# Transformer block on 8 cores: split-bf16 feed-forward products replaced by float32 ones, with another order of loads, statistics and attention work

**Profiler page.** One profiled execution on the slowest core, in us unless ns is written; L12 is line 12 of the kernel. 1 busy time (PEld: TensorE's weight loads), 2 busy tenths in 40 slices (PEclk: granted clock), 3 DMA queues, 4 the chain that ended last, 5 costly groups with the idle time before them and its releaser, 6 DMA issues.

```text
span 2044.1 us, 19794 instructions; the slowest of 8 cores (2009.5 to 2044.1 us)
## 1 busy us (share of the span) xinstructions
PE 1602.8 (78%) x8032; PEld 977.8 (48%) x8032; DVE 626.0 (31%) x859; ACT 213.3 (10%) x286; POOL 49.6 (2%) x47
## 2 busy tenths in 40 slices
PE   3301987887887988789789798889789798779898
PEld 0100425875332435788333333778333343678543
DVE  2311643220132832321031734231031644331021
ACT  0111011110000010110100001111010001111010
POOL 0000000000001000000001000000001000000002
PEclk9655978996898997986889897887799897898799
DMA  8466102004213110200410310200420310200312
GB/s 253 107 158 172 56 0 83 1 1 136 71 42 101 66 40 0 83 1 27 180 43 24 141 42 0 83 1 1 166 71 33 144 42 0 83 1 1 124 43 81
DMA packets 100016, 138.13 MB, mean 68 GB/s; under 512 B 2596, under 2 KB 72488, under 8 KB 99704
## 3 DMA queue, kind: packets, MB, share of 16 engines
q1 hardware_dynamic: 96168, 121.99, 19.0%
q0 software_dynamic: 3760, 14.88, 1.9%
HBM read 115.89 MB, written 20.97 MB: 67 GB/s over the span
## 4 chain that ended last, share of the span: by engine, by line
PE 70%; DVE 9%; DMA 9%; issue 4%; ACT 4%; SPq 2%; DVEq 1%; POOLq 0%; ACTq 0%; POOL 0%
PE psA L177 34%; PE psB L177 27%; PE psS L177 8%; DMA wslot<-w_wo 2%; DMA wslot<-hl_wr_l 2%; DVE pbuf L177 2%; SPq L177 2%; DMA scr<-w_wkf 2%; DVE lbuf L177 2%; DMA scr<-w_wvf 2%; DVEq L177 1%; ACT pbuf L177 1%; DVE lrow L177 1%; DVE xnbuf L177 1%; DVE xmix L177 1%
## 5 line engine op out<-in xcount | busy, mean ns | idle before, releaser
L177 PE MATMUL psA<-xnbuf,wslot 128*128 128x512 f32 x384 | 183.5, 628 | 137.6 <-ACT kbuf L177 126.7
L177 PE MATMUL psA<-xmix,wslot 128*128 128x512 bf16 x768 | 201.2, 426 | 84.2 <-DMA wslot<-hl_wr_l 55.5
L177 PE MATMUL psA<-asub,wslot 128*128 128x112 f32 (+1 forms) x1280 | 203.6, 326 | 77.1 <-DVE xnbuf L177 34.8
L177 PEld LDWEIGHTS psA<-asub,wslot 128*128 128x128 f32 x1280 | 193.7, 239 | 82.7 <-issue 82.7
L177 PE MATMUL psB<-asub,wslot 128*128 128x112 f32 (+1 forms) x1280 | 192.2, 315 | 0.0
L177 PEld LDWEIGHTS psA<-xnbuf,wslot 128*128 128x128 f32 x384 | 74.5, 200 | 235.4 <-issue 235.3
L177 PEld LDWEIGHTS psB<-asub,wslot 128*128 128x128 f32 x1280 | 186.5, 231 | 0.0
L177 PEld LDWEIGHTS psA<-xmix,wslot 128*128 128x128 bf16 x768 | 81.9, 108 | 197.3 <-issue 128.3
L177 PE MATMUL psB<-xmix,wslot 128*128 128x512 bf16 x768 | 171.0, 379 | 0.0
L177 PE MATMUL psB<-xnbuf,wslot 128*128 128x512 f32 (+1 forms) x384 | 127.3, 481 | 0.0
L177 PEld LDWEIGHTS psB<-xmix,wslot 128*128 128x128 bf16 x768 | 74.8, 98 | 93.1 <-issue 3.4
(11 more groups left out here) (89 smaller groups left out, 1309.2 us busy)
## 6 DMA issues: line engine op xcount, KB each, us to landing
wslot<-w_wq SPq DMA_DIRECT2D x8, 2048.0 KB, 19.3
wslot<-w_wo SPq DMA_DIRECT2D x8, 2048.0 KB, 11.8
wslot<-hl_wr_h SPq DMA_DIRECT2D x8, 1024.0 KB, 6.5
wslot<-hl_wr_l SPq DMA_DIRECT2D x8, 1024.0 KB, 8.8
wslot<-hl_wkf_h SPq DMA_DIRECT2D x8, 1024.0 KB, 8.4
wslot<-hl_wkf_l SPq DMA_DIRECT2D x8, 1024.0 KB, 15.4
wslot<-hl_wvf_h SPq DMA_DIRECT2D x8, 1024.0 KB, 5.5
wslot<-hl_wvf_l SPq DMA_DIRECT2D x8, 1024.0 KB, 8.4
```

The costliest lines, as they stand in the source:

```text
L177: inst = getattr(eng, attr)(*a, **kw)
```

**Starting point.**

| | value |
|---|---|
| median time | 2056.71 us |
| profiled execution, its own time | 2045.66 us |
| its span (slowest core, 5) | 2044.1 us |
| spans of the 8 cores | 2009.5 to 2044.1 us |
| TensorE matmul busy | 1602.8 us (78%), 8032 records |
| VectorE / ScalarE / GpSimd busy | 626.0 / 213.3 / 49.6 us |
| mean granted TensorE clock, core 5 | 0.851 |
| DMA | 138.13 MB |
| chain of waits, by engine | TensorE 70%, VectorE 9%, DMA 9%, issue 4%, ScalarE 4% |

**Reference program.**

```python
# x: (4, 4096, 1024) float32; 16 heads of 64, 4 key/value heads
xn = layernorm(x)                                  # over the last axis
q, k, v = xn @ wq.T, xn @ wk.T, xn @ wv.T          # 1024, 256, 256 columns
q, k = rmsnorm(q), rmsnorm(k)                      # per head
# causal attention over the last 17 positions, with ALiBi bias
attn = softmax(q k^T / 8 + bias) @ v @ wo.T
prev = xn shifted by one position
xr = mu_r * xn + (1 - mu_r) * prev
xk = mu_k * xn + (1 - mu_k) * prev
ffn = sigmoid(xr @ W_r.T) * (square(relu(xk @ W_k.T)) @ W_v.T)
out = x + attn + ffn
```

**Modification.** The diff does the following.

- The feed-forward products take float32 operands: 8 matmuls a chunk instead of 24. The split of the weights in the first tile, the bf16 copies in DRAM and the split of the inputs go. The mix of xn with its shifted copy is computed as (xn - prev) * mu + prev, the difference in one operation over all chunks.
- Weight halves take the three slots in strict turn, at other places of the program: the second half of wq after the V projection, both halves of wo during and after the Q projection, the second half of wr right after attention, that of wvf after the K product.
- The V projection stands after the K projection instead of inside the first attention step.
- In an attention step, the PV product and output projection of the subtile before come between the first operation of the softmax and the rest of it.
- The squares of x and the statistics of the next tile stand after the V product instead of between K and V, and before V's last two chunks. They use psA, psB and psPV instead of psS.
- The store of y is one DMA of 2 MB per tile from SyncE instead of two of 1 MB from GpSimd; the load of the next x is on SyncE too.

```diff
-            def emit_mix(idx, mu_, mu1m_, dstbf, extra_t=None):
...
+            s_v.inc(V.tensor_tensor(xm3, xncur, xnprev, op=ALU.subtract))
             for ci in range(NCH):
-                emit_mix(ci, mur, mur1m, xmixbf, extra_t=VMM_LAST)
+                last = V.scalar_tensor_tensor(
+                    xmix[:, 512 * ci: 512 * ci + 512],
+                    xmix[:, 512 * ci: 512 * ci + 512], mur[:, ci:ci + 1],
+                    xnbuf[:, TT * ci + HALO - 1: TT * ci + TT - 1],
+                    op0=ALU.mult, op1=ALU.add)
...
-            if tt == 0:
-                emit_prep("wr", scr, (s_t.h, STATS_T))
-                emit_prep("wkf", scr, None)
-                emit_prep("wvf", scr, None)
...
+            wslot_free[wkvidx % 3] = (s_t.h, s_t.n)
+            wq_info[1] = load_weight_half(wq3, 1)
...
-                wslot_free[wqi] = (s_t.h, s_t.n)
-            wr_info = [load_weight_half_hl("wr", 0, 1), None]
+                wslot_free[wqi % 3] = (s_t.h, s_t.n)
+                if half == 0:
+                    wo_info = [load_weight_half(wo3, 0)]
+                else:
+                    wo_info.append(load_weight_half(wo3, 1))
+            wr_info = [load_weight_half(wr3, 0), None]
...
                 msk, qk_t = emit_qk(ss, qoff, qlen, kw)
+                stt_v = emit_softmax1(msk, qk_t, qlen, kw)
                 if prev is not None:
-                    emit_pv(*prev)
-                pnorm_v = emit_softmax(msk, qk_t, qlen, kw, first_sub=(ss == 0))
-                if ss == 0:
-                    emit_vproj()
-                    wo_info = [load_weight_half(wo3, 0, 0), load_weight_half(wo3, 1, 2)]
-                if prev is not None:
-                    emit_oproj(*prev)
+                    emit_pv_oproj(*prev)
+                pnorm_v = emit_softmax2(qlen, kw, stt_v)
                 emit_transposes(pnorm_v, qlen, kw)
...
-            wkf_info = [load_weight_half_hl("wkf", 0, 0), load_weight_half_hl("wkf", 1, 2)]
+            wr_info[1] = load_weight_half(wr3, 1)
...
-                    for ci in range(NCH):
-                        whc = wbf[:, 512 * ci + 128 * (co % 4):
-                                  512 * ci + 128 * (co % 4) + 128]
-                        wlc = wbf[:, 4096 + 512 * ci + 128 * (co % 4):
-                                  4096 + 512 * ci + 128 * (co % 4) + 128]
-                        rh = rhsbf[:, 512 * ci: 512 * ci + 512]
-                        rl = rhsbf[:, 4096 + 512 * ci: 4096 + 512 * ci + 512]
-                        for lhs, rhs_ in ((whc, rh), (wlc, rh), (whc, rl)):
-                            last = T.matmul(ps[0:128, 0:512], lhs, rhs_,
-                                            start=(k == 0), stop=(k == np_ - 1))
-                            k += 1
...
-            ffn_phase_hl([wr_info[0], wr_info[0]], xmixbf, r_evac, co0=2, co1=4)
-            wslot_free[wr_info[0][0]] = (s_t.h, s_t.n)
-            wr_info[1] = load_weight_half_hl("wr", 1, 1)
-            ffn_phase_hl([None, wr_info[1]], xmixbf, r_evac, co0=4)
+            ffn_phase(wr_info, xmix, r_evac, co0=2)
...
+            wkf_info = [load_weight_half(wkf3, 0), load_weight_half(wkf3, 1)]
...
-            ffn_phase_hl(wkf_info, scrbf, k_evac)
+            ffn_phase(wkf_info, scr, k_evac, stride=TT)
             KMM_LAST = s_t.n
-            if tt + 1 < NT:
-                emit_x2(first=False)
...
+            wvf_info = [load_weight_half(wvf3, 0), load_weight_half(wvf3, 1)]
...
-            ffn_phase_hl(wvf_info, xmixbf, v_evac, mid_cb=stats_cb, mid_at=6)
+            ffn_phase(wvf_info, xmix, v_evac)
...
+            SY.wait_ge(s_g.h, s_g.n)
+            s_y.inc(SY.dma_start(
+                out=yout3[:, :, TILE * tt: TILE * tt + TILE],
+                in_=xnbuf.rearrange("p (c t) -> p c t", t=TT)[:, :, HALO:TT]), 16)
```

More of the change, by code:

```diff
@@ L282, in build_program @@
         V.memset(ones1[:, :], 1.0)
[L283 to L290, removed]
+        s_v.inc(V.memset(invD[:, :], 1.0 / float(D)))
         INIT_V = s_v.n
@@ L301, in build_program, with wslot_view, load_weight_half @@
         yout3 = yout.rearrange("(c p) t -> p c t", p=128)
+        wload_idx = [0]
         wslot_free = [None, None, None]
-        def wslot_view(sl):
+        def wslot_view(idx):
+            sl = idx % 3
             return wslot[:, 4096 * sl: 4096 * (sl + 1)]
-        def load_weight_half(src3, half, sl, kvpair=False):
+        def load_weight_half(src3, half, kvpair=False):
+            idx = wload_idx[0]
+            sl = idx % 3
             if wslot_free[sl] is not None:
@@ L311, in load_weight_half @@
                 SY.wait_ge(sem, cnt)
-            dst = wslot_view(sl)
+            dst = wslot_view(idx)
             if kvpair:
@@ L323, in load_weight_half @@
                     in_=src3[:, :, 512 * half: 512 * (half + 1)]), 16)
[L324 to L389, removed]
+            wload_idx[0] += 1
@@ L393, in build_program @@
+            return (idx, s_ws[sl].n)
+        wkv_info = load_weight_half(None, 0, kvpair=True)
+        wq_info = [load_weight_half(wq3, 0), None]
         bank_free = {"A": None, "B": None}
@@ L453, in build_program @@
-            if tt == 0:
-                emit_ln_stats()
-            STATS_T = LNS["STATS_T"]
+                s_x.inc(SY.dma_start(
+                    out=xbuf.rearrange("p (c t) -> p c t", t=TT),
+                    in_=xin3[:, :, 0:TT]), 16)
+                X_READY = s_x.n
+            V.wait_ge(s_x.h, X_READY)
+            if tt == 0:
+                V.wait_ge(s_c.h, CONST_W)
+            if KMM_LAST is not None:
+                V.wait_ge(s_t.h, KMM_LAST)
+            s_v.inc(V.tensor_tensor(scr[:, 0:NCH * TT], xbuf[:, 0:NCH * TT],
+                                    xbuf[:, 0:NCH * TT], op=ALU.mult))
@@ new lines, in build_program @@
+            XSQ_V = s_v.n
+            T.wait_ge(s_x.h, X_READY)
+            T.wait_ge(s_v.h, INIT_V)
+            if PSPV_GATE is not None:
+                T.wait_ge(PSPV_GATE[0], PSPV_GATE[1])
+            mm_gate("A")
+            for ci in range(NCH):
+                T.matmul(psA[0:1, 0:512], invD[:, 0:1],
+                         xbuf[:, TT * ci: TT * ci + 512],
+                         start=(ci == 0), stop=(ci == NCH - 1))
+            for ci in range(NCH):
+                T.matmul(psPV[0:1, 0:16], invD[:, 0:1],
+                         xbuf[:, TT * ci + 512: TT * ci + TT],
+                         start=(ci == 0), stop=(ci == NCH - 1))
@@ new lines, in build_program @@
+            T.wait_ge(s_v.h, XSQ_V)
+            mm_gate("B")
+            for ci in range(NCH):
+                T.matmul(psB[0:1, 0:512], invD[:, 0:1],
+                         scr[:, TT * ci: TT * ci + 512],
+                         start=(ci == 0), stop=(ci == NCH - 1))
+            for ci in range(NCH):
+                inst = T.matmul(psPV[0:1, 512:528], invD[:, 0:1],
+                                scr[:, TT * ci + 512: TT * ci + TT],
+                                start=(ci == 0), stop=(ci == NCH - 1))
@@ L456, in build_program @@
+            s_t.inc(inst)
+            STATS_T = s_t.n
             r0 = lrow[0:1, 0:TT]
@@ L460, in build_program @@
             V.wait_ge(s_t.h, STATS_T)
-            V.tensor_copy(r0, psS[0:1, 0:TT])
-            s_v.inc(V.tensor_copy(r1, psS[0:1, 1024:1024 + TT]))
+            V.tensor_copy(lrow[0:1, 0:512], psA[0:1, 0:512])
+            V.tensor_copy(lrow[0:1, 512:TT], psPV[0:1, 0:16])
+            V.tensor_copy(lrow[0:1, TT:TT + 512], psB[0:1, 0:512])
+            s_v.inc(V.tensor_copy(lrow[0:1, TT + 512:2 * TT], psPV[0:1, 512:528]))
+            bank_free["A"] = (s_v.h, s_v.n)
+            bank_free["B"] = (s_v.h, s_v.n)
+            psPV_rows_done = (s_v.h, s_v.n)
             V.tensor_tensor(r2, r0, r0, op=ALU.mult)
@@ L473, in build_program @@
             T.wait_ge(s_v.h, LNROWS_V)
+            if PSS_GATE is not None:
+                T.wait_ge(PSS_GATE[0], PSS_GATE[1])
             T.matmul(psS[:, 0:512], ones1[0:1, :], r3[0:1, 0:512], start=True, stop=True)
@@ L481, in build_program @@
             V.wait_ge(s_t.h, LNB_T)
+            if tt > 0:
+                V.wait_ge(s_y.h, 16 * tt)
             xn_chunk_v = []
             for ci in range(NCH):
[L484 to L487, removed]
                 xs = xbuf[:, TT * ci: TT * ci + TT]
@@ L521, in build_program @@
                     bank_free[bank] = (s_s.h, s_s.n)
-            VPROJ_V = [None]
-            def emit_vproj():
-                for g, (goff, glen) in enumerate(VGROUPS):
-                    bank = "A" if (g % 2 == 0) else "B"
-                    ps = psA if bank == "A" else psB
-                    mm_gate(bank)
-                    for ci in range(NCH):
-                        lhs = xnbuf[:, TT * ci + goff: TT * ci + goff + glen]
-                        last = T.matmul(ps[0:glen, 0:256], lhs,
-                                        wkv_v[:, 512 * ci + 256: 512 * ci + 512],
```

(161 more changed lines are left out.)

114 lines of the change are left out of this document (25 added, 89 removed).

**After the run.** The edit cost 4.6% of the run time.

The kernel after the change takes 2154.12 us (median); the kernel before, timed again beside it, 2058.46 us. The ratio is 1.0456 (95% interval 1.0433 to 1.0479): slower by 94 us. Some executions of every kernel had one die at a lower granted clock and were longer; the medians include them, the ratios and the times given for the experiments do not, and without them the kernel after took 2150.6 to 2154.2 us.

A forecast was written before the change was run, and what follows sets the result against it. TensorE was taken to bound the kernel, busy 1602.8 of 2044.1 us. Terms 162 - 127 - 58 - 22 + 50 + 27 + 24 gave +56, lowered to +51 for unsure last terms: 2108 us, range 2062 to 2150.

The forecast's parts named there:

- the attention steps: In 16 attention steps, evictions before the softmax's reduce and multiply idle TensorE, which restarts at half clock: 3 us each, +50 us.
- The feed-forward products: 96 output chunks go from 24 bf16 matmuls in 5.18 us to 8 float32 ones in 6.87 us: +162 us.
- The split of the weights: The splitting that held back ScalarE's copy of the first K product for 126.7 us goes: -127 us.
- lump of 24 us: First half of w_wr landing after its first use, and y stored in one piece at the end: +24 us, estimated.
- The waits for w_wr: Second half of w_wr asked for earlier, removing waits of 55.5 us and some half clock after them: -58 us.
- the squares of x: They no longer stand between K and V, where they cost 23.4 us and slow clock afterwards: -22 us.
- The V projection: It no longer fills the first softmax of each tile, leaving about 6.5 us a tile uncovered: +27 us.
- The way to end not slower: Attention steps cost nothing more, a long full-clock TensorE run repaying the gap: about 2036 us; no separate chance given.

**Why the prediction missed, and what made the kernel slower.**

The forecast was 2108 us, within 2062 to 2150, slower; the kernel took 2154.12 us against 2058.46 us. The direction was right; the size, 51 us, was about half of the 94 that came, because one term, the attention steps, was less than half its real size.

In what follows a chunk is one block of 128 output features, and an attention step has four kinds of TensorE work: QK (queries times keys), the transposes of the softmax, PV (softmax times V, for the subtile before) and that subtile's output projection, eight chunks of 128-row matmuls.

**The main cause.** Two things made the kernel slower, and together they outweigh some 220 us of gains: the float32 form of the feed-forward products and the new order of work inside the attention steps. With bf16 products alone put back (the low parts left out, operands read with a stride) the kernel took 2002.8 to 2004.6 us, 145 us less. With the attention orders alone put back it took 2027.4 to 2028.7 us, 121 us less, and was faster than the kernel before the change (ratio 0.9868). So without the new order the change would have been a gain, float32 products and all.

**The feed-forward products, forecast +162 us: right.** A chunk took 5.18 us as 24 bf16 matmuls and 6.87 us as 8 float32 ones. That is 216 ns for a bf16 matmul and 859 ns for a float32 one, a factor of 3.98. The Trainium skill, "FP8 and Floating Point Precision", section "TensorE Precision Notes", says that true float32 makes four passes through the array; the traces agree. Three bf16 products are therefore cheaper than one of float32. The rows of before had both durations, and with bf16 products back no wait took the gain away: 145 us measured, and an estimated 22 more without the stride of that run.

**The split of the weights, forecast -127 us: right, but a load order was missed.** The split and its wait of 126.7 us are gone. Up to the end of the first Q projection the kernel gained 95.0 us, with a V projection of 18.2 us now inside that stretch. Corrected for it and for the start of the statistics at 39.3 us instead of 24.2 us, 128 us are gained. Those 15 us of delay come from asking for x behind the first weights: with x first the kernel took 2136.3 to 2138.6 us, 14 us less. The diff had this and the forecast did not name it. Its lump of 24 us, for a late first half of w_wr and the store of y in one piece, covered the 15 by luck: TensorE waited 1.6 us for w_wr in all, and the stretch behind the last matmul grew by 1.5 us.

**The waits for w_wr, forecast -58 us, and for the squares of x, -22 us: right, a little small.** No run put these back alone; what they were worth is read from the stages. The six R chunks behind attention should cost 24 x 1.69 = 40.6 us more by their float32 form, and took 26.0 us less: 67 us gained. The K and V products should cost 64 x 1.69 = 108.2 us more, and took 34.9 + 46.8 = 81.7 us more: 26 us gained.

**The V projection, forecast +27 us: right in number, partly by luck.** Attention and V projection together cost 149 us more; 121 us of that are the orders, which leaves 28. The forecast counted the idle time that V no longer fills. It left out that QK, the transposes and PV behind the unfilled gap run at the half clock, and that TensorE no longer waits for w_wo, 22.9 us in all before. The two pull in opposite directions: with V put back inside the first softmax, and half of w_wo still loaded early, the kernel gained 38 us, to 1991.7 and 1993.0 us.

**The attention steps, forecast +50 us: measured 121 us.** This is the step that failed. It was said that TensorE would idle 5.7 us before the transposes instead of 3.73 us inside the projection, which is what the trace shows (5.69), and would restart at the half clock, at some 3 us a step. A step measured 37.15 us against 29.94, 7.2 us more. Two things were missing from the 3 us.

- The half clock was priced too low. The gap itself is 2.0 us longer, which leaves 1 us of the 3 for the clock. Before, the half clock stood over two projection chunks, dense matmuls of 128 rows, and the granted clock was back at 1.00 after 6.6 us. In its new place it stood over the transposes, QK and PV: these took 3.22, 6.42 and 5.35 us, 15.7 us at a granted clock of 0.50 to 0.53, against 1.70, 3.38 and 1.75 us before, while the projection got only 3.1 us of it back. With the softmax's steps alone put back ahead of the evictions, transposes and QK took 1.70 and 3.37 us again and the kernel 2060.3 to 2063.9 us, 88 us less. The longer gap is not the reason: in the same place one of 11.05 us was followed by 15.3 us of half clock, hardly different.
- The order of the 16 PV matmuls was not noticed in the diff. Before, neighbours wrote the lower and the upper 64 partitions of PSUM in turn; after, eight write the lower half and then eight the upper. At the full clock that is 1.75 against 2.95 us, at the half clock 3.25 against some 5.5. An estimate from the 859 ns of a float32 matmul of 512 columns gives 16 x 859 x 112 / 512 = 3.0 us for 16 of 112 columns one after the other: that is the order of after, and in the order of before neighbours must overlap. The Trainium skill, "TensorE: Matmul & The Clock Gate", Part 3 on packing small matmuls, states that matmuls at different tile positions of the array can run concurrently, and that the column position follows from the partition at which the output starts; the traces agree. With this order alone put back the kernel took 2142.1 to 2142.7 us, only about 10 us less, since the projection behind PV then began earlier, still at the half clock; on top of the softmax's order it was worth 33 us.

With these figures the sum comes out. The three gains are 128, 67 and 26 us, the losses 162, 121, 28 and 15, and 1.5 at the end: +106.5, against 106.9 between the two profiled spans.

**The way to end not slower.** It was said that the long run of TensorE at the full clock during the projection might give back what the gap takes. It gives back a part: the projections' 112-column matmuls are busy 250.5 us instead of 280.5. That is 30 us, against 131 us more in transposes, QK and PV (58.8 + 106.8 + 94.9 = 260.5 us busy against 31.5 + 62.8 + 35.4 = 129.7). So it does not carry the result.

**What to carry to other kernels.**

When a gap moves, price what runs after it, not only the gap: a few microseconds of waiting were followed by 6.6 us of half clock over two projection chunks in one place, and by 15.7 us of it over transposes, QK and PV in the other. Here the unavoidable gap did least harm in front of dense full-height matmuls. Read small loops in a diff for which PSUM partitions neighbouring matmuls write. A filler that keeps TensorE going through the softmax can be worth more than the idle time that it fills, since it also hands the next work a full clock: the V projection took 27 us out of the idle time in front of the transposes (44.2 to 17.1 us, now in front of V's own chunks), and the kernel gained 38.

**What the runs showed of the hardware.**

- PV, 16 matmuls with 64 output partitions, 112 columns, in 32 records. Outputs in alternating halves: 1.75 us at a granted clock of 1.00, 3.25 us at 0.50. Eight and eight: 2.95 us at 1.00, 5.50 us at 0.51.
- After a gap, the half clock lasted about 6 us over the projection, and 15.7 us over transposes, QK and PV in the kernel after; in the runs with the alternating PV order it lasted from about 13 to 21.8 us from the start of the transposes, and in most steps reached into the projection. The length of the gap made little difference: 5.69 and 11.05 us gave 15.7 and 15.3 us, and 126.66 us in front of dense 512-column matmuls gave about 5.3 us. Whether the shape of the matmuls or the short wait of 0.77 us between transposes and QK keeps the clock down was not tried.
- Saving time at the half clock can be lost again: with the alternating order alone, PV of the 112-query subtiles was 31.4 us shorter in all (81.7 to 50.3 us), the projections 23.4 us longer (250.5 to 273.9), and the kernel gained about 10 us.
- bf16 operands read with a stride of two cost 5.41 us per 24 matmuls against 5.18 us for packed ones.
